# Graph attention: one column of source rows in every fourth step moves from a GpSimd gather to SyncE's row transfers

### What is the reference?

```python
h = (layernorm(x) @ W).reshape(n, 4, 64)
a_src, a_dst = einsum('nhf,hf->nh', h, att_src), einsum('nhf,hf->nh', h, att_dst)
e = leaky_relu(a_src[src] + a_dst[dst], 0.2)
m = segment_max(e, dst); num = exp(e - m[dst])
alpha = num / segment_sum(num, dst)[dst]
x = x + relu(segment_sum(alpha[:, :, None] * h[src], dst).reshape(n, 256) + bias)
y = layernorm(x)
for _ in range(30):                       # y and x: 6250 x 256
    y = y + 0.01 * tanh(y)
    y = layernorm(y * sigmoid(y)) * ln_w + ln_b
    y = y @ ffn_W.T + ffn_b
x = x + y
```

### What does the change do?

In 30 of the 124 steps (7, 11, ..., 123) the thirteenth column is no longer gathered. SyncE loads the column's 128 row numbers from `srcp` into one partition, reads them into registers 16 at a time, and issues one transfer of one row for each partition into a staging tile `pull`. The 128 transfers are spread over four steps, 32 behind each store of `sums`. ScalarE copies the staged column (128 x 264) into `G`, and VectorE waits for that copy in these steps. GpSimd issues 12 gathers in place of 13 in them, and the ring of six semaphores counts the gathers that are left. `pull` shares its memory with a scratch tile of the preparation, and the feed-forward stage uses two semaphores for its own rows in place of one for each part.

```diff
+EVERY = 4
+PULLED = [k for k in range(R + 1, STEPS) if k % EVERY == EVERY - 1]
...
+        pull = spent[:, 0:2 * ROW].rearrange("p (a c) -> p a c", a=2)
+        nums = lastd[0:1, 0:2, :].bitcast(U32)
...
+        def gathers(steps):
+            return steps * T - sum(k < steps for k in PULLED)
...
+        def pull_numbers(sp, n):
+
+            if n < len(PULLED):
+                c = PULLED[n] * T + T - 1
+                with nc.allow_non_contiguous_dma(reason="a column's indices"):
+                    sp.dma_start(nums[0:1, n % 2, :], srcp.rearrange("(p c) -> c p", c=CW)[c:c + 1, :]).then_inc(s_nums, 16)
+
+        def pull_rows(sp, regs, n, part):
+
+            if part == 0:
+                sp.wait_ge(s_nums, 16 * (n + 1))
+                wait_count(sp, s_pulled, n - 1)
+            for p0 in range(part * P // EVERY, (part + 1) * P // EVERY, len(regs)):
+                sp.load(regs, nums[0:1, n % 2, p0:p0 + len(regs)])
+                for i, reg in enumerate(regs):
+                    sp.dma_start(pull[p0 + i:p0 + i + 1, n % 2, :], haug[bass.ds(sp.snap(reg), 1), :]).then_inc(s_pull[n % 4], 16)
+            if part == 0:
+                pull_numbers(sp, n + 1)
+
         def sync_attend(sp):
+            regs = [sp.alloc_register(f"pull{n}") for n in range(16)]
+            pull_numbers(sp, 0)
             for k in range(R, STEPS + R):
...
                 sp.dma_start(sums[0:EPAD, :].rearrange("(p c) f -> p c f", c=CW)[:, (k - R) * T:(k - R + 1) * T, :],
                              G[:, k % R, :, :]).then_inc(s_st[k % R], 16)
+                if k // EVERY * EVERY + EVERY - 1 in PULLED:
+                    pull_rows(sp, regs, PULLED.index(k // EVERY * EVERY + EVERY - 1), k % EVERY)
...
+            def pulled(k):
+                n = PULLED.index(k)
+                act.wait_ge(s_pull[n % 4], 16 * P * (n // 4 + 1))
+                wait_count(act, s_st[k % R], 16 * (k // R))
+                nc.scalar.activation(G[:, k % R, T - 1, :], pull[:, n % 2, :], ACT.Copy).then_inc(s_pulled, 1)
...
             for k in range(STEPS):
                 weights(k)
+                if k + 1 in PULLED:
+                    pulled(k + 1)
...
-                for t in range(T):
-                    n = k * T + t
+                for t in range(T - (k in PULLED)):
+                    n = gathers(k) + t
...
+                if k in PULLED:
+                    dve.wait_ge(s_pulled, PULLED.index(k) + 1)
```

More of the change, by code:

```diff
@@ L40 @@
 LATE = STEPS - 5
+EVERY = 4
+PULLED = [k for k in range(R + 1, STEPS) if k % EVERY == EVERY - 1]
+assert R % EVERY == 0
 SB = 403
@@ L381, in attention @@
         JB = 3
-        junk2 = sb("junk2", [P, JB, SB], BF16)
+        spent = sb("spent", [P, (JB * SB + 1) // 2])
+        assert 2 * ROW <= (JB * SB + 1) // 2
+        junk2 = spent[:, :].bitcast(BF16)[:, 0:JB * SB].rearrange("p (j c) -> p j c", j=JB)
         sign1 = sb("sign1", [P, NS])
@@ L488, in attention @@
         s_idx = [sem(f"s_idx{n}") for n in range(2)]
+        s_nums = sem("s_nums")
+        s_pull = [sem(f"s_pull{n}") for n in range(4)]
+        s_pulled = sem("s_pulled")
         s_st = [sem(f"s_st{u}") for u in range(R)]
@@ L514, in by_head @@
             return ap.rearrange("p (h l) -> p h l", l=L)
+        def gathers(steps):
+            return steps * T - sum(k < steps for k in PULLED)
         def gathered(eng, k):
             for q in range(FLY):
-                eng.wait_ge(s_g[q], 16 * (((k + 1) * T - q + FLY - 1) // FLY))
+                eng.wait_ge(s_g[q], 16 * ((gathers(k + 1) - q + FLY - 1) // FLY))
         def sync_prepare(sp):
@@ L1154, in scan_ffn @@
         ps_m = psum[:, 6 * 512:6 * 512 + C]
-        s_own = [sem(f"s_own{b}") for b in range(NF)]
+        s_own = [sem(f"s_own{n}") for n in range(2)]
         s_S = [sem(f"s_S{q}") for q in range(FLY)]
@@ L1205, in own_rows @@
                 t0, t1 = FT[b:b + 2]
-                sp.dma_start(own[:, b % 2, 0:t1 - t0, :], haug.rearrange("(p i) c -> p i c", i=NT)[:, t0:t1, :]).then_inc(s_own[b], 16)
+                sp.dma_start(own[:, b % 2, 0:t1 - t0, :], haug.rearrange("(p i) c -> p i c", i=NT)[:, t0:t1, :]).then_inc(s_own[b % 2], 16)
             def send(q):
@@ L1277, in own_tile @@
                 if i == 0:
-                    pool.wait_ge(s_own[b], 16)
+                    pool.wait_ge(s_own[b % 2], 16 * (b // 2 + 1))
                     pool.wait_ge(s_part, b + 1)
@@ L1337, in own_tile @@
                 if i == 0:
-                    act.wait_ge(s_own[b], 16)
+                    act.wait_ge(s_own[b % 2], 16 * (b // 2 + 1))
                     act.wait_ge(s_part, b + 1)
@@ L1519, in all_weighted @@
                 ch.add(gathered(b, 0, n))
-                dve.wait_ge(s_own[b], 16)
+                dve.wait_ge(s_own[b % 2], 16 * (b // 2 + 1))
                 own_rows(b, OWN_ACT[b], n).then_inc(s_scaled, 1)
```

### What did one profiled run look like?

One profiled execution on the slowest core, in us unless ns is written; L12 is line 12 of the kernel. 1 busy time (PEld: TensorE's weight loads), 2 busy tenths in 40 slices (PEclk: granted clock), 3 DMA queues, 4 the chain that ended last, 5 costly groups with the idle time before them and its releaser, 6 DMA issues.

```text
span 3757.8 us, 39061 instructions
## 1 busy us (share of the span) xinstructions
PE 1551.8 (41%) x7642; PEld 1337.0 (36%) x7642; DVE 3043.3 (81%) x7257; ACT 2416.9 (64%) x3681; POOL 3004.6 (80%) x2891
## 2 busy tenths in 40 slices
PE   2400000000000000000000028999999999999998
PEld 1300000000000000000000027888888888888877
DVE  7477887778777877887777867889888888888888
ACT  4344444444444444444444547799999999999987
POOL 7777777777777777777777748989989898989986
PEclk8755555555555555555555559999999999999999
DMA  7366666666666666666666640067777677777776
GB/s 204 130 201 211 213 221 221 216 210 218 221 216 212 215 219 218 209 216 221 221 209 215 235 148 16 17 160 192 182 183 188 172 183 174 177 177 172 180 187 177
DMA packets 622501, 709.96 MB, mean 189 GB/s; under 512 B 491273, under 2 KB 493354, under 8 KB 605862
## 3 DMA queue, kind: packets, MB, share of 16 engines
q1 hardware_dynamic: 536900, 476.12, 42.3%
q0 software_dynamic: 83824, 230.16, 20.7%
q10 hardware_dynamic: 1536, 1.18, 0.1%
HBM read 249.79 MB, written 347.14 MB: 159 GB/s over the span
## 4 chain that ended last, share of the span: by engine, by line
POOL 41%; PE 23%; issue 18%; DMA 8%; ACT 5%; DVE 2%; SPq 1%; ACTq 0%; POOLq 0%; DVEq 0%
POOL G L732 36%; PE ps L1663 19%; DMA G<-haug,idx 4%; POOL h L1288 3%; DMA turned<-hs 2%; PE ps L1649 2%; ACT hs L1385 2%; DMA h2T<-turned 1%; ACT th L1396 1%; ACT h L1373 1%; PE psum L1011 1%; POOL rs L1295 1%; SPq L1216 1%; POOL S L1265 0%; DVE Hs L1573 0%
## 5 line engine op out<-in xcount | busy, mean ns | idle before, releaser
L732 POOL DMA_INDIRECT G<-haug,idx x1612 | 1524.9, 946 | 497.0 <-issue 484.1
L1663 PE MATMUL ps<-WT,h2T 128*128 128x256 f32 x5880 | 1340.4, 381 | 24.8 <-DMA h2T<-turned 23.2
L1663 PEld LDWEIGHTS ps<-WT,h2T 128*128 128x128 f32 x5880 | 1092.7, 191 | 174.1 <-DMA h2T<-turned 37.2
L1288 POOL TENSOR_TENSOR h<-Hs,th 128x512 f32<-128x512 f32 (+1 forms) x750 | 935.7, 1258 | 132.5 <-ACT th L1396 127.6
L968 DVE TENSOR_TENSOR_SCAN RS<-keep,psum 128x845 f32<-128x845 f32 x496 | 939.7, 1897 | 0.2
L1053 PE MATMUL psum<-AD,ones 128*128 128x512 f32 x2 | 2.1, 1141 | 2051.3 <-DVE AD L1070 2051.3
L639 ACT ACTIVATE G<-RS 128x845 f32<-128x845 f32 x496 | 782.2, 1724 | 26.6 <-DVE RS L968 25.5
L1573 DVE SCALAR_TENSOR_TENSOR Hs<-ps,rs,b 128x256 f32<-128x256 f32 x1470 | 675.8, 460 | 149.5 <-PE ps L1663 136.9
L1053 PEld LDWEIGHTS psum<-AD,ones 128*128 128x128 f32 x2 | 0.5, 310 | 2051.6 <-DVE AD L1070 2051.6
L631 ACT ACTIVATE decay<-el,ZC 128x4 f32<-128x4 f32 x124 | 37.1, 299 | 1045.5 <-DVE el L938 1045.5
L1555 DVE BATCH_NORM_STATS2 cst<-h 128x6 f32<-128x256 f32 x1470 | 546.8, 412 | 46.1 <-ACT h L1373 44.4
(11 more groups left out here) (164 smaller groups left out, 1185.3 us busy)
## 6 DMA issues: line engine op xcount, KB each, us to landing
sums<-G SPq DMA_DIRECT2D x124, 1716.0 KB, 6.6
turned<-hs SPq DMA_DIRECT2D x424, 256.0 KB
G<-haug,idx POOLq DMA_INDIRECT x1612, 2.8
h2T<-turned SPq DMA_TRANSPOSE x424, 3.4
haug<-G SPq DMA_DIRECT2D x7, 924.0 KB, 3.7
X<-x SPq DMA_DIRECT2D x7, 784.0 KB, 24.5
own<-haug SPq DMA_DIRECT2D x5, 924.0 KB, 5.1
adz<-G SPq DMA_DIRECT2D x4, 830.5 KB, 36.2
```

What stands on the lines that cost most here:

```text
L732: pool.indirect_dma_start(out=G[:, u, t, :], out_offset=None, in_=haug[:, :], in_offset=bass.IndirectOffsetOnAxis(ap=idx[:, i % 2, u * T + ...
L1288: g.tensor_tensor(h1[:, q.t, 0:n], chunk_rows(Hs, q.j, q.w), th[:, q.t, 0:n], ALU.add).then_inc(s_add, 1)
L1663: last = nc.tensor.matmul(ps_g[q.u][:, a * C:(a + 1) * C], h2T[:, q.u, (a * 2 + k) * P:(a * 2 + k + 1) * P], WT[:, k, :], start=(k == 0), ...
```

### How long did it take before?

| | |
|---|---|
| time, median of 3 runs | 3757.19 us (3756.64 to 3759.23) |
| the profiled execution, time / span | 3759.61 us / 3757.8 us |
| busy share of the span: TensorE, VectorE, ScalarE, GpSimd | 41%, 81%, 64%, 80% |
| attention stage, 250 to 2050 us: VectorE, ScalarE, GpSimd busy in 1800 us | 1419.81, 843.24, 1359.09 us |
| the same stretch: busy share of the DMA engines | 0.64 |
| chain of waits that ended last: gather line L732 | 36% of the span |

### What was predicted before the run?

The prediction took GpSimd's issue of gathers to bound the attention stage: 3757 us less 37 us for 30 gathers gives 3720 us, plus 3 us for slower landings makes 3723 us, range 3715 to 3960 us.

### What happened to the run time?

Run time went up by 10.2%.

The kernel became slower: 4139.94 us (4136.5 to 4143.47, 8 runs) against 3758.21 us (3754.84 to 3761.09, 8 runs), a ratio of 1.1016 with a 95% interval of 1.1004 to 1.1028. That is 382 us more. The profiled execution took 4141.12 us, its span is 4139.3 us.

The account below looks back on a forecast made before the run.

Parts of the forecast that it names:

- GpSimd's gathers set the step, and 30 fewer save 37.4 us: Attention stage: bound by GpSimd's issue of gathers at 1.246 us each; taking away 30 of 1612 saves 37.4 us.
- VectorE did not take over: Attention stage: VectorE needs about 12.9 us a step, under the 15.0 us of 12 gathers, so it does not take over.
- A turn of SyncE takes 14 us and fits: Attention stage: SyncE's rows at 11 us and loads at 3 us make 14 us, within a step of about 15.9 us.
- its two terms for register work: SyncE's turn: an estimated 0.35 us a row with its register work, 11 us, and 3 us for the register loads.
- the fitting case: SyncE's 14 us turn fits the step, likeliest time 3723 us; chance of a faster kernel 0.54.
- The preparation stage prices the issue of a transfer at 0.22 to 0.47 us: SyncE's issue: 0.22 us for a single-partition transfer, 0.47 us for larger ones, so 32 cost 7 to 15 us before register loads.
- A queue that keeps up costs nothing, with 11 us to spare for the store: SyncE's store: issued 14.2 us after the next step's logit sum, lands 6.6 us later, buffer wanted at 32.4 us.
- ScalarE's copy takes a third of a microsecond and fits: Attention stage: ScalarE's added copy of 128 x 264 costs a third of a microsecond and fits its idle time.
- a way to a slower kernel, 20 us a turn and 4210 us: SyncE at 0.55 us a row takes 20 us, sets 120 steps instead of 16.2 us, ending about 4210 us; slower 0.40.

### Why was the prediction wrong?

The prediction forecast 3723 us with a range of 3715 to 3960 us and gave faster 0.54; the measured time is 4139.94 us, outside the range and the other way. The main cause: SyncE needs 19.5 us for one turn (a store, two register loads, 32 row transfers), and the step that it has to keep up with takes 15.9 us. So SyncE sets the step in place of GpSimd. The stores then go out late, and GpSimd waits for the buffer that each of them frees. Leaving out only the register loads and register addresses, with all 3840 transfers kept, brought the turn to 12.7 us and the time to 3724.16 us.

- GpSimd's gathers set the step, and 30 fewer save 37.4 us: right. With the thirteenth column simply not fetched in 30 steps, the kernel took 3723.59 us beside 3759.48 us before, 35.9 us less. VectorE did not take over.
- A turn of SyncE takes 14 us and fits: this is the step that failed. It was made of 11 us for 32 rows, at an estimated 0.35 us each with their register work, and 3 us for the loads. Measured: 0.42 us from row to row, 13.4 us for 32. The two loads took 3.04 and 1.23 us in a turn read from the trace, 4.3 us together, and the first transfers behind a store take up to 1.37 us where 0.23 us is usual, 0.8 us a turn. These and the store, the gaps and the loads of indices and numbers, about 1 us, were not in the sum. The prediction had 2 us between its 14 us and the step, less than it was wrong by, and its two terms for register work rested on no measurement; it still made the fitting case the likelier one.
- The preparation stage prices the issue of a transfer at 0.22 to 0.47 us: right for a transfer with a fixed address (12.3 us for 32, with the delay behind the store, is 0.38 us each). What no row of before had was the register work, 6.3 us a turn: the same kernel without it fits the step.
- A queue that keeps up costs nothing, with 11 us to spare for the store: right as a condition. With a column fetched in every eighth step, 16 rows a turn in place of 32, SyncE's work took 10.9 us, it waited 5.3 us for the next store, and the kernel took 3743.2 us, 16.3 us less than before. But slack helps against one late store, not against a turn that is 3.6 us too long each time. It was also nearer 10 us than 11: the prediction counted it as if a step's gathers began with the logit sum of the step before, and they begin some 2 us ahead of it (1218.89 us against 1220.71 us in the kernel before). It was used up in three turns: GpSimd's first wait for a store in the changed kernel is in the fourth turn, at 274 us.
- ScalarE's copy takes a third of a microsecond and fits: right that it fits, it takes 0.42 us. ScalarE did wait for the staged column, 149.0 us in 30 waits, but as a consequence: nothing waited for its copy, and in the run without the register loads and addresses the same copy stands in the same place and ScalarE loses no time before it.
- The prediction named a way to a slower kernel, 20 us a turn and 4210 us, from 0.55 us a row. That is what happened, with a turn of 19.5 us, but from other parts: 0.42 us a row, and the rest from the loads and the delay behind the store. (19.5 - 15.9) x 120 = 432 us over a kernel that fits at 3724 us gives an estimated 4156 us, 16 us above the measured time; the slack of some 10 us that the first three turns use up, which this sum leaves out, would be most of the difference.
- The delay behind a store is not what decides alone: 19.5 us less the 2.6 us of delay is an estimated 16.9 us a turn, still above 15.9 us. No run took the delay away.

### What carries over to other kernels?

Moving work to an idle engine pays as long as the engine's whole turn, with its own register loads and the delays behind its other transfers, is shorter than the step; beyond that each missing microsecond is paid once a step. Here turns of 10.9 and 12.7 us kept the gain of the gathers taken away (16 us for 14 of them, 35 us for 30) and 19.5 us a turn lost 382 us, so the number of pieces a turn is the thing to size, from a measured turn and not from the transfer's own duration. Before moving a transfer to another queue to escape a delay, look whether the delay follows the transfer rather than the queue.

### What did the runs show of the hardware?

- A row transfer whose address is in a register takes 0.42 us of SyncE from one to the next. Its issue, 228 ns in the median, is about half of that. A load of 16 registers takes 1.23 us when no store was issued just before it. The Trainium skill, "DMA: Bandwidth & Descriptors", section "Latency and other measured facts", states a floor of about 600 ns for such a load. The trace agrees: all 240 loads of the changed kernel took at least 1131 ns.
- Behind the issue of a store of 1716 KB, SyncE loses 2 to 3 us in whatever comes next: 3.04 in place of 1.23 us in a register load, or 0.5 to 0.9 in place of 0.23 us in four transfers when the load had been moved away. Summed over the stage it is 2.6 us a turn in the changed kernel, 2.5 us with the load moved away, and 2.7 us when ScalarE issues the store. Where it arises is open.
- The Trainium skill, same page, section "Issuing engines are not separate DMA queues", states that transfers issued by ScalarE, SyncE or GpSimd run on the same 16 DMA engines, and that issuing from several saves only the time to initiate. The trace agrees on the latter: with the store on ScalarE a turn of SyncE fell by 0.3 us, about the 0.36 us of the store's issue. The same section calls the time to initiate usually small beside the transfer; for these rows of 1 KB, 0.42 us each with their register work, SyncE's issuing set the time of the whole stage.
